# A transformer block with two attentions: ScalarE takes three small steps over from VectorE, GpSimd splits the attention values, and the order of work is written anew

## The chip, the cores and the metric

One core of a Trainium2 chip runs the whole kernel as one program. The metric is the device time of one execution in microseconds (us); lower is better. Engines are named as in the profile: PE (TensorE), PEld (its weight loads), DVE (VectorE), ACT (ScalarE), POOL (GpSimd) and SP (SyncE, which issues DMAs here). PSUM is the memory that PE writes, SBUF the one beside it.

## The reference

16 samples; each has x of 256 tokens x 256, a condition vector of 256 and a context of 256 tokens x 192. Everything is float32.

```
attn_in  = adaln(x, cond)                 # layernorm(x)*w+b, then *(1+g(cond)) + bt(cond)
x        = attn(attn_in, attn_in) + x     # 16 heads of 64, rotary q and k, softmax, @wo + bo
cross_in = adaln(x, cond)
x        = attn(cross_in, layernorm(context)) + x
h        = gelu(adaln2(x, cond) @ ff_w1 + ff_b1)
x        = h @ ff_w2 + ff_b2 + x
```

## The kernel before

The samples go through in 8 iterations of two. An iteration has four attention passes (self and cross attention of two samples that are shifted against each other), each of 8 pairs of heads: 32 pairs an iteration, 256 in all. Matrix products in reduced precision are made from two float16 parts of each operand, high = f16(a) and low = f16(a - high), in three products (high x high, high x low, low x high). The scores are multiplied in float32.

For each pair of heads there is a chain. PE fills a tile `ps_scores` (two buffers of 128 x 1024, L1193). DVE takes the negated row maxima of four blocks (L800). ACT makes four exponentials in place, each with a row sum (L927). DVE scales the four row sums by 1/1024 (L806) and takes the reciprocal (L809). ACT writes the high part of the probabilities, four blocks (L937). DVE writes the low part, four blocks (L817). SP transposes both by DMA, and PE multiplies them with the values three pairs later (L1213). The scores of pair g wait until the low part of pair g-2 is made, because they use the same buffer:

```
pe.wait_ge(probs_low, pair(b, g - 2))
```

Beside the chain, units of the next passes are made: rotary q and k (PE L1069 and L1103, DVE L753, a swap of rows by DMA, POOL L625), values (PE fills a bank, ACT L946 makes the high part, DVE L786 the low part), output projections with the residual (DVE L776), the feed-forward layer (ACT L971 with the GELU, PE L1160), and LayerNorms: DVE makes the statistics (L704 to L712), POOL the power -0.5 (L610) and the normalised rows (L584), PE transposes them into a bank (L1079), DVE applies gain and shift to two blocks of 128 x 256 from PSUM into `y_T` (L728), ACT makes the high part (L955, L959), POOL the low part (L593; L739 on DVE for the context). An iteration has 8 such norms (six `ln` and `ff`, two of the context) and 16 value tiles of 128 x 512. All of these fill three PSUM banks in turn, and PE waits before each for the step that frees the bank (`emptied_for`).

The order of work is written out by hand. `make_schedule` gives each step a moment in units of one pair, sorts all steps by it, and every engine walks through this one list and does those steps that are its own. An engine never does a later step before an earlier one, so a step that waits holds up all behind it on its engine. In `PAIR_TIME`, "recip": 1.02 means that the reciprocal of pair g is placed at 0.02 of the step of pair g+1.

Of the kernel before, what the change touches and what calls it, by code (L numbers as in the profile page):

```python
# [27 lines left out]
ALU = mybir.AluOpType  # L28
# [3 lines left out]
P = 128  # L32
# [57 lines left out]
def make_schedule():  # L90
# [3 lines left out]
    def put(moment, kind, x):  # L94
        items.append((moment % STEPS, kind, x, int(moment // STEPS)))
# [8 lines left out]
    def values(t, n, tt, half):  # L104
        put(t, "bank", ("v", n, tt, half))
        put(t + V_TIME["v high"], "v high", (n, tt, half))
        put(t + V_TIME["v low"], "v low", (n, tt, half))

# [54 lines left out]
def offset(kind, x):  # L163

    if kind == "bank":
        kind, x = x[0], (x[1] if x[0] == "lnT" else x[1:])
    if kind in ("stats", "pow", "norm", "lnT", "affine", "bias", "ln high", "ln low"):
        return {"ln": LN_IT[x[1]], "ctx": 0, "ff": -1}[x[0]]
    if kind in ("unit", "v", "parts", "rope add", "v high", "v low"):
# [50 lines left out]
def block_kernel(nc, t):  # L220

    with ExitStack() as ctx:
# [109 lines left out]
        swapped = [sem(f"swapped{i}") for i in range(SIN_SLOTS)]  # L332
        v_high_made, v_ready = sem("v_high_made"), sem("v_ready")
        scores_made, max_made, probs_made, sum_scaled, inv_made = (
# [4 lines left out]
        gelu_made = sem("gelu_made")  # L339
        sp_passed, dve_passed, pool_passed = sem("sp_passed"), sem("dve_passed"), sem("pool_passed")  # L340

        CREDIT = 96
        credited = [*x_loaded, *c_loaded, *stored, bank_filled, stats_made, moments_made, var_made, rstd_made,
                    x_hat_made, y_T_made, a_high_made, a_T_ready, ctx_T_ready, biased_made, residual_made, parts_made, roped_made,
                    *swapped, v_high_made, v_ready, scores_made, max_made, probs_made, sum_scaled, inv_made,
                    probs_high, probs_low, *turned, pv_made, o_high_made, o_T_ready, gelu_made]
# [68 lines left out]
        def emptied_for(b, w):  # L415
# [141 lines left out]
        def _(pool):  # L557
# [14 lines left out]
            def layernorm_apply(b, x):  # L572
# [13 lines left out]
                last.then_inc(x_hat_made, 1)  # L586

            def layernorm_low(b, x):

# [6 lines left out]
            def body(b, items):  # L596
                for kind, x, wrap in items:
# [19 lines left out]
                    elif kind == "rope add":  # L617
                        c = UNIT_ORDER.index(x)
                        if not there:
# [6 lines left out]
                                                in0=x_cos[c % COS_SLOTS][:], in1=swap[c % SIN_SLOTS][:],  # L626
                                                op=ALU.add).then_inc(roped_made, 1)
                    elif kind == "ln low" and x[0] != "ctx":
                        if there:
# [22 lines left out]
        def _(dve):  # L652
# [60 lines left out]

            def layernorm_affine(b, it, x):

                kind, at = x
                w = BANK_USES.index(("lnT", x))
                src = bank_of(w)
                dve.wait_ge(bank_filled, filled(b, w))
                for k, (_, rows) in enumerate(widths(kind)):  # L720
                    if kind == "ctx":
                        g, s = vec["ca_lnc_w"][0:rows, k:k + 1], vec["ca_lnc_b"][0:rows, k:k + 1]
                    else:
                        which = "2" if kind == "ff" else "1"
                        slot = at if kind == "ff" else PASSES[at][1]
                        g = gain[which][:, k, bass.ds(it * SLOTS + slot, 1)]
                        s = shift[which][:, k, bass.ds(it * SLOTS + slot, 1)]
                    last = nc.vector.tensor_scalar(y_T[0:rows, k, :], src[0:rows, k * N:(k + 1) * N], g, s,  # L728
                                                   ALU.mult, ALU.add)
                last.then_inc(y_T_made, 1)  # L730

            def context_low(b, x):
# [46 lines left out]

            def v_low(b, x):  # L780

                n, tt, half = x
                w = BANK_USES.index(("v",) + x)
                high, low = [v[n % 2][:, i, tt, half * CHUNK:(half + 1) * CHUNK] for i in range(2)]
                dve.wait_ge(v_high_made, v_no(b, x))
                nc.vector.scalar_tensor_tensor(out=low, in0=bank_of(w)[:], scalar=1.0 / W_SCALE, in1=high, op0=ALU.mult,  # L786
                                               op1=ALU.subtract).then_inc(v_ready, 1)

            def o_low(b, quad):
# [33 lines left out]
            def body(b, items):  # L823
                for kind, x, wrap in items:
                    if kind in PAIR_TIME:
# [8 lines left out]
                        elif kind == "recip" and what == "hole":  # L834
                            stand_in(dve, sum_scaled, pair(b, g))
                            stand_in(dve, inv_made, pair(b, g))
# [26 lines left out]
                    elif kind == "norm":  # L863
                        if isinstance(b, int) and b == -1 and x == ("ln", 0):
                            for i in range(FIRST_SLABS):
                                split(i)
                    elif kind == "affine":
                        if there:
                            layernorm_affine(ib, it, x)
                        else:  # L870
                            stand_in(dve, y_T_made, normed(ib, x))
                    elif kind == "ln low" and x[0] == "ctx":
# [9 lines left out]
                    elif kind == "residual":  # L882
                        if there:
                            add_residual(ib, it, x)
                        else:
                            stand_in(dve, residual_made, residual(ib, x))
                    elif kind == "v low":
                        if there:
                            v_low(ib, x)
                        else:  # L890
                            stand_in(dve, v_ready, v_no(ib, x))

# [8 lines left out]
        def _(act):  # L901
# [17 lines left out]
            def exponentials(b, g):  # L919
# [3 lines left out]
                for i in range(2):  # L923
                    for tt in range(TT):
# [15 lines left out]

            def v_high(b, x):

                n, tt, half = x
# [40 lines left out]
            def body(b, items):  # L984
                for kind, x, wrap in items:
                    if kind in PAIR_TIME:
# [8 lines left out]
                        elif kind == "exp" and what == "hole":  # L995
                            stand_in(act, probs_made, pair(b, g))
                        elif kind == "probs high" and what == "run":
                            split_high(b, g)
# [14 lines left out]
                    elif kind == "split":  # L1013
                        if isinstance(b, int) and b == 0:
                            split(x)
                    elif kind == "v high":
                        if there:
                            v_high(ib, x)
                        else:
                            stand_in(act, v_high_made, v_no(ib, x))  # L1020
                    elif kind == "ln high":
# [253 lines left out]
```

## Time and profile before

| | us |
|---|---|
| median of 3 runs (lowest, highest) | 1759.25 (1753.46, 1764.6) |
| the profiled execution, its own time | 1762.04 |
| its span in the profile | 1758.8 |
| busy DVE, PE, ACT, POOL | 1526.8, 1482.4, 1199.4, 635.7 |

The time of the profiled execution is 3.2 us more than its span. Busy times count each moment once, also where two instructions of an engine overlap. The mean of a group of instructions is the full duration of one, so consecutive instructions can start closer together than their durations say.

### The profile page before, as it was taken

Reading aid. Unit: us, or ns where it says so; the run is one execution under the profiler, and the core shown is the slowest. Engines: PE = TensorE matmul, PEld = TensorE weight load, DVE = VectorE, ACT = ScalarE, POOL = GpSimd, SP = SyncE. Lnnn points to the kernel's source line nnn. Section 1 sums busy time; section 2 is a strip of 40 time slices with the busy share of each in tenths; the row PEclk is TensorE's granted clock in tenths of the full one; section 3 lists DMA queues with packets and bytes.
Section 4 is the critical chain, followed back from the end, with each engine's and each line's share of the span. In section 5 each row is a group of like instructions: output and inputs, shape, how many; then the busy total and the mean of one; then the engine's idle time right before and its main releaser. Section 6 shows DMA issues by size and latency. Waiting matters only on the chain. (4 is left out here: it accounts for less than half of the span.)

```text
span 1758.8 us, 38646 instructions
## 1 busy us (share of the span) xinstructions
PE 1482.4 (84%) x11874; PEld 1030.7 (59%) x11874; DVE 1526.8 (87%) x3162; ACT 1199.4 (68%) x3607; POOL 635.7 (36%) x551
## 2 busy tenths in 40 slices
PE   1658789989898988989898988989889898998875
PEld 1335556657575655657565665757566565756554
DVE  2587998999989999999999999899989999998651
ACT  1264767777686867768686776868677777878371
POOL 2405244343424433343434424342443334332401
PEclk9869999999999999999999999999999999999877
DMA  6273675656565565655666565656656565565441
GB/s 206 86 166 98 144 141 123 146 131 139 126 145 130 125 128 134 141 128 136 128 143 133 131 140 127 136 133 141 130 129 135 132 140 129 127 151 120 91 86 29
DMA packets 597154, 228.00 MB, mean 130 GB/s; under 512 B 545600, under 2 KB 562896, under 8 KB 596432
## 3 DMA queue, kind: packets, MB, share of 16 engines
q1 hardware_dynamic: 587792, 220.29, 56.6%
q10 hardware_dynamic: 9152, 5.13, 1.1%
q8 instruction: 106, 1.74, 0.4%
q14 instruction: 104, 0.85, 0.2%
HBM read 19.82 MB, written 4.19 MB: 14 GB/s over the span
## 5 line engine op out<-in xcount | busy, mean ns | idle before, releaser
L937 ACT ACTIVATE probs<-ps_scores,row_inv 128x256 f16<-128x256 f32 x1024 | 401.8, 476 | 313.5 <-DVE row_inv L809 310.9
L927 ACT ACTIVATE ps_scores<-ps_scores,neg_max 128x256 f32<-128x256 f32 x1024 | 458.4, 450 | 80.8 <-DVE neg_max L800 79.5
L817 DVE SCALAR_TENSOR_TENSOR probs<-ps_scores,row_inv,probs 128x256 f16<-128x256 f32 x1024 | 422.8, 475 | 30.1 <-ACT probs L937 26.8
L1193 PE MATMUL ps_scores<-k_T,q_T 64*128 64x256 f32 x2048 | 304.8, 417 | 167.9 <-DVE probs L817 154.0
L1193 PEld LDWEIGHTS ps_scores<-k_T,q_T 64*128 64x128 f32 x2048 | 186.2, 193 | 242.3 <-DVE probs L817 158.0
L800 DVE TENSOR_REDUCE neg_max<-ps_scores 128x4 f32<-128x1024 f32 x256 | 311.2, 1216 | 8.9 <-PE ps_scores L1193 8.9
L610 POOL TENSOR_TENSOR rstd<-var_eps,minus_half 128x2 f32<-128x2 f32 x64 | 47.6, 744 | 595.1 <-DVE var_eps L712 595.1
L1213 PE MATMUL ps_o<-turned_space,v 128*64 128x256 f16 x3072 | 232.2, 290 | 13.8 <-DMA turned_space<-probs 6.9
L1213 PEld LDWEIGHTS ps_o<-turned_space,v 128*64 128x64 f16 x3072 | 156.7, 114 | 108.0 <-issue 76.8
L927 ACT ACTIVATION_READ_ACCUMULATOR ps_scores<-ps_scores,neg_max 128x1 f32 x1024 | 212.9, 208 | 0.0
L625 POOL TENSOR_TENSOR q_T<-x_cos,swap 128x512 f32<-128x512 f32 x128 | 162.3, 1268 | 76.9 <-DMA swap<-x_sin 63.4
L625 POOL TENSOR_TENSOR k_T<-x_cos,swap 128x512 f32<-128x512 f32 x128 | 162.5, 1269 | 61.2 <-DMA swap<-x_sin 54.0
L806 DVE TENSOR_SCALAR row_sum<-row_sum 128x4 f32<-128x4 f32 x256 | 97.6, 381 | 38.1 <-ACT ps_scores L927 35.2
L1160 PE MATMUL bank<-w,h_T 128*128 128x256 f32 x512 | 120.4, 389 | 2.4 <-ACT h_T L971 2.1
L946 ACT ACTIVATE v<-bank 128x512 f16<-128x512 f32 x128 | 77.1, 610 | 56.0 <-PE bank L1069 37.4
L593 POOL TENSOR_TENSOR ln_T_low<-y_T,ln_T_high 128x512 f16<-128x512 f32 x32 | 37.1, 1158 | 215.2 <-ACT ln_T_high L955 193.1
L753 DVE TENSOR_TENSOR x_cos<-bank,rope_cos_q 128x512 f32<-128x512 f32 x128 | 88.6, 692 | 22.8 <-PE bank L1069 9.6
L1160 PEld LDWEIGHTS bank<-w,h_T 128*128 128x128 f32 x512 | 96.7, 194 | 18.8 <-issue 3.3
L753 DVE TENSOR_TENSOR x_cos<-bank,rope_cos_k 128x512 f32<-128x512 f32 x128 | 88.5, 692 | 21.0 <-PE bank L1069 7.3
L981 ACT ACTIVATE o_parts<-ps_o 128x512 f16<-128x512 f32 x128 | 78.7, 615 | 35.9 <-PE ps_o L1213 34.2
L1069 PE MATMUL bank<-w_ca_o_high,o_parts 128*128 128x256 f16 x512 | 95.4, 284 | 1.6 <-DVE o_parts L794 1.5
L1069 PE MATMUL bank<-ln_T_high,w_sa_q_high 128*128 128x256 f16 x256 | 71.5, 279 | 22.2 <-DVE v L786 16.9
(122 smaller groups left out, 3194.0 us busy)
## 6 DMA issues: line engine op xcount, KB each, us to landing
swap<-x_sin SPq DMA_DIRECT2D x512, 128.0 KB, 2.1
x_in<-in_x SPq DMA_DIRECT2D x16, 256.0 KB, 2.8
turned_space<-probs SPq DMA_TRANSPOSE x256, 4.4
out<-x_res ACTq DMA_DIRECT2D x16, 256.0 KB, 3.1
c_in<-in_ctx SPq DMA_DIRECT2D x16, 192.0 KB, 2.7
v<-in_L_xcond_sa_wq SPq DMA_DIRECT2D x1, 1024.0 KB, 9.8
h_T<-in_L_xcond_sa_wkv SPq DMA_DIRECT2D x1, 1024.0 KB, 11.3
turned_space<-in_L_xcond_sa_wkv SPq DMA_DIRECT2D x1, 1024.0 KB, 13.4
```

The costliest lines, as they stand in the source:

```text
L625: nc.gpsimd.tensor_tensor(out=qk_T[part][:, 2 * u:2 * u + 2, :].rearrange("p a n -> p (a n)"), in0=x_cos[c % COS_SLOTS][:], in1=swap[c % S ...
L753: last = nc.vector.tensor_tensor(out=dst[:].rearrange("p (a n) -> p a n", a=2), in0=src, in1=table[part][:].unsqueeze(1).broadcast_to([P, ...
L800: nc.vector.tensor_reduce(out=neg_max[:, g % NP, :], in_=ps_scores[g % 2][:].rearrange("p (a m) -> p a m", m=N), axis=AX.X, op=ALU.max, ne ...
L806: nc.vector.tensor_scalar(row_sum[:, g % NP, :], row_sum[:, g % NP, :], 1.0 / P_SCALE, None, ALU.mult).then_inc(sum_scaled, 1)
L817: last = nc.vector.scalar_tensor_tensor(out=probs_16[j][:, 1, a * N:(a + 1) * N], in0=ps_scores[j][:, a * N:(a + 1) * N], scalar=row_inv[: ...
L927: last = nc.scalar.activation(block, block, ACT.Exp, bias=neg_max[:, j, a:a + 1], accum_out=row_sum[:, j, a:a + 1])
L937: last = nc.scalar.activation(probs_16[j][:, 0, a * N:(a + 1) * N], ps_scores[j][:, a * N:(a + 1) * N], ACT.Copy, scale=row_inv[:, j, a:a ...
L981: nc.scalar.activation(o_T[0][:, 2 * q:2 * q + 2, :].rearrange("p a n -> p (a n)"), ps_o[:], ACT.Copy, scale=1.0 / P_SCALE).then_inc(o_hig ...
L1069: mm = nc.tensor.matmul(dst, stationary[a], moving[b], start=first and i == 0, stop=last and i == len(TERMS) - 1)
L1160: last = nc.tensor.matmul(dst[:, tt * D:(tt + 1) * D], h_T[:, m, tt * P:(tt + 1) * P], w_2[:, m, :], start=m == tiles[0], stop=m == tiles[-1])
L1193: last = nc.tensor.matmul(ps_scores[g % 2][:, at:at + N], q[rows, s, tt * P:(tt + 1) * P], k[rows, s, :], start=True, stop=True)
L1213: last = nc.tensor.matmul(ps_o[rows, col:col + N], v[n % 2][:, vi, m, head:head + DH], p_T[pi][:, i, :, m, :], start=m == 0 and j == 0, st ...
```

## The change

Three steps leave DVE for ACT or POOL, and the moments in the tables are new.

- The scaling of the row sums is an ACT instruction behind the exponentials of the same pair (after a wait for these); DVE keeps the reciprocal.
- Gain and shift of the norms are two ACT instructions (Identity, with a scale and a bias per partition). They also wait for the low part of the norm before, which reads `y_T`.
- A value tile is copied whole by ACT into one of two new float32 tiles `v_whole`, which frees its bank; POOL makes the high part from it by a copy and the low part by a subtraction. The copy waits until the low part of two tiles before is made.

```diff
-PAIR_TIME = {"step": 0, "max": 0.2, "exp": 0.64, "recip": 1.02, "probs high": 1.03, "probs low": 1.31, "turn": 1.5,
-             "pv": 3.08}
+PAIR_TIME = {"step": 0, "max": 0.24, "exp": 0.61, "recip": 1.11, "probs high": 1.03, "probs low": 1.31, "turn": 1.19,
+             "pv": 3.04}
-UNIT_TIME = {"unit": 0.96, "parts": 1.1, "rope add": 3.43}
-NORM_TIME = {"stats": 0.5, "pow": 0.5, "norm": 0.6, "lnT": 2.49, "affine": 2.56, "bias": 2.01, "ln high": 3.48,
+UNIT_TIME = {"unit": 0.96, "parts": 1.21, "rope add": 3.48}
+NORM_TIME = {"stats": 0.5, "pow": 0.86, "norm": 1.35, "lnT": 2.49, "affine": 2.76, "bias": 2.58, "ln high": 3.48,
              "ln low": 3.57}
-V_TIME = {"v high": 0.08, "v low": 0.4}
+V_TIME = {"v copy": 0.02, "v high": 0.6, "v low": 0.78}
-EVEN_TIME = {"wo": [1.5, 3.38], "ln": 0, "ff": 3.27, "v": [4.02, 4.37, 5.98, 6.98], "hidden": [7.43, 8.03, 8.14,
-             9.4], "out": [9.24, 10.73], "store": 11.02}
-ODD_TIME = {"wo": [3.78, 4.52], "ctx": 0.04, "ln": 4.3, "v": [5.06, 6, 6.8, 7.96]}
+EVEN_TIME = {"wo": [1.5, 3.38], "ln": 0.06, "ff": 2.99, "v": [4.62, 4.88, 6.69, 6.99], "hidden": [7.17, 8, 8.07,
+             9.12], "out": [9.97, 10.57], "store": 11.02}
+ODD_TIME = {"wo": [3.82, 4.52], "ctx": 0, "ln": 4.26, "v": [5.08, 5.6, 6.94, 7.8]}
...
+        v_whole = sb("v_whole", [P, 2, CHUNK])
...
             if u[0] == "v":
-                return v_ready, v_no(b, u[1:])
+                return v_copied, v_no(b, u[1:])
...
+            def v_high(b, x):
+                n, tt, half = x
+                pool.wait_ge(v_copied, v_no(b, x))
+                pool.sem_inc(pool_passed, 1)
+                nc.gpsimd.tensor_copy(v[n % 2][:, 0, tt, half * CHUNK:(half + 1) * CHUNK],
+                                      v_whole[:, V_ORDER.index(x) % 2, :]).then_inc(v_high_made, 1)
+            def v_low(b, x):
+                n, tt, half = x
+                high, low = [v[n % 2][:, i, tt, half * CHUNK:(half + 1) * CHUNK] for i in range(2)]
+                pool.wait_ge(v_high_made, v_no(b, x))
+                nc.gpsimd.tensor_tensor(out=low, in0=v_whole[:, V_ORDER.index(x) % 2, :], in1=high,
+                                        op=ALU.subtract).then_inc(v_ready, 1)
...
             def row_inverse(b, g):
-                dve.wait_ge(probs_made, pair(b, g))
-                nc.vector.tensor_scalar(row_sum[:, g % NP, :], row_sum[:, g % NP, :], 1.0 / P_SCALE, None,
-                                        ALU.mult).then_inc(sum_scaled, 1)
                 dve.wait_ge(sum_scaled, pair(b, g))
...
                 last.then_inc(probs_made, 1)
+                act.wait_ge(probs_made, pair(b, g))
+                nc.scalar.activation(row_sum[:, j, :], row_sum[:, j, :], ACT.Copy,
+                                     scale=1.0 / P_SCALE).then_inc(sum_scaled, 1)
...
-                nc.scalar.activation(v[n % 2][:, 0, tt, half * CHUNK:(half + 1) * CHUNK], bank_of(w)[:],
-                                     ACT.Copy, scale=1.0 / W_SCALE).then_inc(v_high_made, 1)
+                act.wait_ge(v_ready, v_no(b, x) - 2)
+                nc.scalar.activation(v_whole[:, V_ORDER.index(x) % 2, :], bank_of(w)[:], ACT.Copy,
+                                     scale=1.0 / W_SCALE).then_inc(v_copied, 1)
+            def layernorm_affine(b, it, x):
...
+                act.wait_ge(bank_filled, filled(b, w))
+                n = NORMS.index(x)
+                act.wait_ge(*operand_ready(b - (0 if n else 1), NORMS[n - 1]))
...
+                    last = nc.scalar.activation(y_T[0:rows, k, :], src[0:rows, k * N:(k + 1) * N], ACT.Identity,
+                                                bias=s, scale=g)
+                last.then_inc(y_T_made, 1)
```

## Rows read from the trace of the kernel before

**Rows 1.** The page, part 1: busy time of each engine over the whole span.

```profile
span 1758.8 us, 38646 instructions
...
PE 1482.4 (84%) x11874; PEld 1030.7 (59%) x11874; DVE 1526.8 (87%) x3162; ACT 1199.4 (68%) x3607; POOL 635.7 (36%) x551
```

**Rows 2.** Busy time in six stretches of 200 us: first and sum. Last: clock, DMA, GB/s.

```profile
300.00:500.00 200.00, 178.97 (x1482) 125.08 (x1480) 187.56 (x392) 147.70 (x450) 78.44 (x68) 0.99 0.61 135
...
sum 1200.00, PE 1071.51 PEld 747.31 DVE 1122.61 ACT 881.54 POOL 470.40; mean PE 178.59 PEld 124.55 DVE 187.10 ACT 146.92 POOL 78.40
```

**Rows 3.** Waits in 300 to 1500 us: total, times, longest.

```profile
ACT probs L937 <- DVE row_inv L809: 247.8, 160, 3.5
...
PE ps_scores L1193 <- DVE probs L817: 93.0, 91, 2.2
ACT ps_scores L927 <- DVE neg_max L800: 62.1, 107, 0.9
...
PEld bank L1069 <- DVE v L786: 25.4, 18, 1.9
```

**Rows 4.** Groups of DVE instructions, 300 to 1500 us: busy, mean ns, idle before.

```profile
L800 DVE TENSOR_REDUCE neg_max<-ps_scores 128x4 f32<-128x1024 f32 x191 | 232.0, 1215 | 0.6 <-PE ps_scores L1193 0.6
L806 DVE TENSOR_SCALAR row_sum<-row_sum 128x4 f32<-128x4 f32 x192 | 76.7, 400 | 24.2 <-ACT ps_scores L927 21.7 <-issue 2.5
...
L786 DVE SCALAR_TENSOR_TENSOR v<-bank,v 128x512 f16<-128x512 f32 x96 | 65.3, 680 | 0.0
...
L728 DVE TENSOR_SCALAR y_T<-bank,gain,shift 128x256 f32<-128x256 f32 x72 | 35.5, 535 | 0.0
...
L728 DVE TENSOR_SCALAR y_T<-bank,vec_ca_lnc_w,vec_ca_lnc_b 128x256 f32<-128x256 f32 (+1 forms) x24 | 11.7, 531 | 0.0
```

**Rows 5.** Single lines of DVE, 300 to 1500 us: shortest, median, longest ns.

```profile
L806 DVE TENSOR_SCALAR row_sum<-row_sum x192: 156/161/1257, 301.9 to 1499.8; 128x4 f32<-128x4 f32 x192
...
L817 DVE SCALAR_TENSOR_TENSOR probs<-ps_scores,row_inv,probs x764: 472/475/485, 305.3 to 1498.8; 128x256 f16<-128x256 f32 x191
```

**Rows 6.** Timeline of POOL, then of DVE, around 332 us: start, us.

```profile
331.84 1.26 POOL L641 TENSOR_TENSOR x_res<-x_res,bias_cross 128x512 f32<-128x512 f32 x1
...
331.33 0.68 DVE L786 SCALAR_TENSOR_TENSOR v<-bank,v 128x512 f16<-128x512 f32 x1
331.93 1.20 DVE L806 TENSOR_SCALAR row_sum<-row_sum 128x4 f32<-128x4 f32 x1
333.17 0.18 DVE L809 RECIPROCAL row_inv<-row_sum 128x4 f32<-128x4 f32 x1
```

**Rows 7.** Groups of ACT instructions, 300 to 1500 us.

```profile
L937 ACT ACTIVATE probs<-ps_scores,row_inv 128x256 f16<-128x256 f32 x764 | 299.8, 476 | 249.4 <-DVE row_inv L809 247.8 <-DMA turned_space<-probs 1.6
...
L946 ACT ACTIVATE v<-bank 128x512 f16<-128x512 f32 x96 | 57.8, 613 | 0.7 <-PE bank L1123 0.2
L971 ACT ACTIVATE h_T<-bank,ff_b 128x256 f32<-128x256 f32 x90 | 37.1, 500 | 0.3
```

**Rows 8.** Timeline of ACT, 1690 to 1716 us, where little but the chain is left.

```profile
1692.20 0.47 ACT L927 ACTIVATE ps_scores<-ps_scores,neg_max 128x256 f32<-128x256 f32 x1
...
1693.90 0.24 ACT L927 ACTIVATION_READ_ACCUMULATOR ps_scores<-ps_scores,neg_max 128x1 f32 x1
1694.60 1.57 ACT L937 ACTIVATE probs<-ps_scores,row_inv 128x256 f16<-128x256 f32 x4 [0.45 <-DVE row_inv L809]
...
1711.59 0.45 ACT L927 ACTIVATE ps_scores<-ps_scores,neg_max 128x256 f32<-128x256 f32 x1 [0.36 <-DVE neg_max L800]
```

**Rows 9.** Timeline of DVE in the same stretch.

```profile
1694.18 0.17 DVE L806 TENSOR_SCALAR row_sum<-row_sum 128x4 f32<-128x4 f32 x1 [0.16 <-ACT ps_scores L927]
1694.38 0.18 DVE L809 RECIPROCAL row_inv<-row_sum 128x4 f32<-128x4 f32 x1
```

**Rows 10.** Groups of POOL instructions, 300 to 1500 us.

```profile
L625 POOL TENSOR_TENSOR k_T<-x_cos,swap 128x512 f32<-128x512 f32 x96 | 121.9, 1270 | 35.0 <-DMA swap<-x_sin 35.0
...
L593 POOL TENSOR_TENSOR ln_T_low<-y_T,ln_T_high 128x512 f16<-128x512 f32 x24 | 27.8, 1159 | 172.5 <-ACT ln_T_high L955 172.5
```

More of the change, by code:

```diff
@@ L105, in values @@
         put(t, "bank", ("v", n, tt, half))
-        put(t + V_TIME["v high"], "v high", (n, tt, half))
-        put(t + V_TIME["v low"], "v low", (n, tt, half))
+        for kind, lag in V_TIME.items():
+            put(t + lag, kind, (n, tt, half))
     def output(t, x):
@@ L168, in offset @@
         return {"ln": LN_IT[x[1]], "ctx": 0, "ff": -1}[x[0]]
-    if kind in ("unit", "v", "parts", "rope add", "v high", "v low"):
+    if kind in ("unit", "v", "parts", "rope add", "v copy", "v high", "v low"):
         return MAKE_IT[x[0]]
@@ L332, in block_kernel @@
         swapped = [sem(f"swapped{i}") for i in range(SIN_SLOTS)]
-        v_high_made, v_ready = sem("v_high_made"), sem("v_ready")
+        v_copied, v_high_made, v_ready = sem("v_copied"), sem("v_high_made"), sem("v_ready")
         scores_made, max_made, probs_made, sum_scaled, inv_made = (
@@ L339, in block_kernel @@
         gelu_made = sem("gelu_made")
-        sp_passed, dve_passed, pool_passed = sem("sp_passed"), sem("dve_passed"), sem("pool_passed")
+        sp_passed, dve_passed, pool_passed, act_passed = (
+            sem("sp_passed"), sem("dve_passed"), sem("pool_passed"), sem("act_passed"))
         CREDIT = 96
@@ L344, in block_kernel @@
                     x_hat_made, y_T_made, a_high_made, a_T_ready, ctx_T_ready, biased_made, residual_made, parts_made, roped_made,
-                    *swapped, v_high_made, v_ready, scores_made, max_made, probs_made, sum_scaled, inv_made,
+                    *swapped, v_copied, v_high_made, v_ready, scores_made, max_made, probs_made, sum_scaled, inv_made,
                     probs_high, probs_low, *turned, pv_made, o_high_made, o_T_ready, gelu_made]
@@ L627, in body @@
                                                 op=ALU.add).then_inc(roped_made, 1)
+                    elif kind == "v high":
+                        if there:
+                            v_high(ib, x)
+                        else:
+                            stand_in(pool, v_high_made, v_no(ib, x))
+                    elif kind == "v low":
+                        if there:
+                            v_low(ib, x)
+                        else:
+                            stand_in(pool, v_ready, v_no(ib, x))
                     elif kind == "ln low" and x[0] != "ctx":
@@ L712, in layernorm_stats @@
                 nc.vector.tensor_scalar(var_eps[j][:], moments[j][:, :, 1], EPS, None, ALU.add).then_inc(var_made, 1)
[L714 to L730, printed above, removed]
             def context_low(b, x):
@@ L778, in add_residual @@
                                                op1=ALU.add).then_inc(residual_made, 1)
[L780 to L787, printed above, removed]
             def o_low(b, quad):
@@ L834, in body @@
                         elif kind == "recip" and what == "hole":
-                            stand_in(dve, sum_scaled, pair(b, g))
                             stand_in(dve, inv_made, pair(b, g))
@@ L866, in body @@
                                 split(i)
[L867 to L871, printed above, removed]
                     elif kind == "ln low" and x[0] == "ctx":
@@ L886, in body @@
                             stand_in(dve, residual_made, residual(ib, x))
[L887 to L891, printed above, removed]
             body(-1, SCHEDULE)
@@ L939, in split_high, with v_copy @@
                 last.then_inc(probs_high, 1)
-            def v_high(b, x):
-                n, tt, half = x
+            def v_copy(b, x):
                 w = BANK_USES.index(("v",) + x)
                 act.wait_ge(bank_filled, filled(b, w))
-                nc.scalar.activation(v[n % 2][:, 0, tt, half * CHUNK:(half + 1) * CHUNK], bank_of(w)[:],
-                                     ACT.Copy, scale=1.0 / W_SCALE).then_inc(v_high_made, 1)
+                act.wait_ge(v_ready, v_no(b, x) - 2)
+                nc.scalar.activation(v_whole[:, V_ORDER.index(x) % 2, :], bank_of(w)[:], ACT.Copy,
+                                     scale=1.0 / W_SCALE).then_inc(v_copied, 1)
+            def layernorm_affine(b, it, x):
+                kind, at = x
+                w = BANK_USES.index(("lnT", x))
+                src = bank_of(w)
+                act.wait_ge(bank_filled, filled(b, w))
+                n = NORMS.index(x)
+                act.wait_ge(*operand_ready(b - (0 if n else 1), NORMS[n - 1]))
+                act.sem_inc(act_passed, 1)
+                for k, (_, rows) in enumerate(widths(kind)):
+                    if kind == "ctx":
+                        g, s = vec["ca_lnc_w"][0:rows, k:k + 1], vec["ca_lnc_b"][0:rows, k:k + 1]
+                    else:
+                        which = "2" if kind == "ff" else "1"
+                        slot = at if kind == "ff" else PASSES[at][1]
+                        g = gain[which][:, k, bass.ds(it * SLOTS + slot, 1)]
+                        s = shift[which][:, k, bass.ds(it * SLOTS + slot, 1)]
+                    last = nc.scalar.activation(y_T[0:rows, k, :], src[0:rows, k * N:(k + 1) * N], ACT.Identity,
+                                                bias=s, scale=g)
+                last.then_inc(y_T_made, 1)
             def layernorm_high(b, x):
@@ L996, in body @@
                             stand_in(act, probs_made, pair(b, g))
+                            stand_in(act, sum_scaled, pair(b, g))
                         elif kind == "probs high" and what == "run":
@@ L1015, in body @@
                             split(x)
-                    elif kind == "v high":
+                    elif kind == "v copy":
                         if there:
-                            v_high(ib, x)
+                            v_copy(ib, x)
                         else:
-                            stand_in(act, v_high_made, v_no(ib, x))
+                            stand_in(act, v_copied, v_no(ib, x))
+                    elif kind == "affine":
+                        if there:
+                            layernorm_affine(ib, it, x)
+                        else:
+                            stand_in(act, y_T_made, normed(ib, x))
                     elif kind == "ln high":
```

## The prediction

> **What bounds the kernel now.** I read the page's busy times first. DVE is busy 87% of the span and PE 84% [rows 1], but these shares mix the middle with a start and an end in which little runs. So the second view is the table of stretches from 300 to 1500 us, which leaves both out [rows 2]. In these 1200 us lie 191 row maxima and 192 scalings of row sums [rows 4], that is 191.5 pairs, so one pair takes 1200 / 191.5 = 6.27 us. Divided by the same 191.5, the sums of [rows 2] are 5.86 us of DVE a pair, 5.60 of PE, 4.60 of ACT and 2.46 of POOL. DVE is full but for 0.40 us; PE, second, lies only 0.26 us below DVE. That is the most important number here: whatever is taken from DVE, no more than 6.27 - 5.60 = 0.67 us a pair can be won, since PE's work is not touched. The clock doesn't help either: it is at 0.99 of its upper level of 2.4 GHz already [rows 2].
>
> The third view, the waits, shows that DVE is what the others wait for: ACT stands 247.8 us before the high parts until DVE has the reciprocal, 62.1 us before the exponentials until DVE has the maxima, and PE 93.0 us before the scores until DVE has the low part [rows 3]. PE's last wait is 93.0 / 191.5 = 0.49 us of the 0.67 that PE is idle in a pair. So a lighter DVE shortens the wait that ends last before PE, and the change goes at the right engine.
>
> **What leaves DVE.** (1) Row sums: 76.7 us in the stretch, 0.40 us a pair [rows 4]. The view of single lines shows why so small an instruction (128 x 4) costs 400 ns in the mean: its median is 161, its longest 1257 [rows 5]. The timeline has such a long one: it starts at 331.93, just after a POOL addition began at 331.84, and ends at 333.13, as that one does at 333.10 [rows 6]. It was held until POOL was through. 76.7 us are 192 x 0.161 of work and 46 us of being held, all of it between exponentials and reciprocal, where ACT waits. (2) Low part of the values: 96 in the stretch [rows 4]. The next instruction starts 0.60 us after one [rows 6], which makes 96 x 0.60 / 191.5 = 0.30 us a pair. (3) Gain and shift: 72 + 24 instructions [rows 4] of 0.535 us, less the same overlap of 0.08, make 96 x 0.455 / 191.5 = 0.23 us. In all 0.93 us; DVE comes down from 5.86 to 4.93 us a pair.
>
> The Trainium skill (SBUF — State Buffer, "Who interferes with whom") has the rule behind (1): a tensor_scalar in a two-port mode and a GpSimd instruction exclude each other for the whole length of the one that came first. By that rule, as in the row, the 46 us disappear with the instruction, so it changes no term of the sum.
>
> **What ACT gets.** The scaling of 128 x 4 has no row on ACT. Its nearest rows are the reading of an accumulator, 0.24 us [rows 8], and an activation of 128 x 256, 0.476 us [rows 7]; I take 0.24, since four columns are nearer to one than to 256, and keep 0 to 0.48 for the range. Gain and shift: two activations from PSUM of 128 x 256 with a bias per partition take 0.500 us each [rows 7], less an overlap of 0.08 as between those of DVE; 96 x 0.42 / 191.5 = 0.21 us a pair. The copy of a value tile has the size and source of the high part that it replaces, 0.613 us [rows 7], so nothing. ACT goes from 4.60 to 5.05 us a pair. The new activations are an Identity, which is in no row; the nearest bounds are nothing at all and two table loads around each norm. ACT copies stand between exponentials without a load, and I take nothing.
>
> ACT's own chain matters more than its load. At the end of the trace, with little else running, the exponentials start at 1692.20, the accumulator is read by 1694.14 and the high part runs from 1694.60 to 1696.17 [rows 8]: 3.97 us, of which 0.46 is the way over DVE, two instructions of 0.17 and 0.18 with about 0.04 around each [rows 9]. New: 0.04 + 0.24 on ACT + 0.04 + 0.18 on DVE + 0.04 = 0.54, so 0.08 longer (between -0.15 and +0.3 by the bounds above). Without the chain's 3.51 us of busy time ACT has 4.60 - 3.51 = 1.09 us of other work a pair. One in-order pass is then 3.97 + 0.08 + 1.09 + 0.21 = 5.35 us a pair if none of the other work falls into the gap of 0.54. That is still under PE's 5.60. By the new moments the norms' two activations stand between the exponentials (0.61) and the high part (1.03), that is in a gap where ACT waits anyway.
>
> **What POOL gets.** A low part has the form of L593, 1.16 us [rows 10]. The copy for the high part reads one input; I take 1.16 too, at most 1.27 as for two float32 inputs [rows 10], at least half of 1.16. 96 x 2.32 / 191.5 = 1.16 us a pair, so POOL has 3.62 us, 60% of a pair of 6 us. It is hidden: the values are used a pass later, and POOL stands 172.5 / 24 = 7.2 us before the low parts of the norms [rows 10]. If POOL were late the price would be ACT's, whose copy waits for the low part of two tiles before.
>
> Against this change speaks the Trainium skill (Perfetto Trace Analysis, "Optimizing Scalar/DVE Operations"): GpSimd and DVE share a port, so moving work between them might not help. The trace bears this out only for the scaling that leaves: the low parts of the probabilities, four a pair, all last 472 to 485 ns while POOL is busy 39% of the time [rows 2, 5].
>
> **Banks, waits and the order.** A value bank is now free after ACT's copy and no longer after DVE's low part, for which PE's queue waited 25.4 us in the stretch [rows 3]; that is part of PE's idle time, not a second gain. The new waits on ACT (the copy for a bank and a low part, the norm for a bank and the norm before) have exponentials and high parts behind them, for which DVE, SP and PE wait. The high part of a value, now placed at +0.08, waited 0.7 us in 96 times [rows 7], so I take nothing for +0.02. On SP the transposition (now 0.19 of a step) comes before the swap of rows (0.21); both still go out after what they need, and POOL's addition, 2.3 pairs later, has room for it. The other moments I take as neutral.
>
> **The sum.** After the change the fullest engine is PE with 5.60 us a pair; ACT's chain follows with 5.35, DVE with 4.93. No engine reaches its own sum in this fixed order: DVE, the fullest before, needed 6.27 us for 5.86, a factor of 1.07. With the same factor PE's 5.60 become 5.99, a gain of 0.28 us a pair. A second reading agrees: at the end of the trace four pairs take 1711.59 - 1692.20 = 19.39 us, 4.85 each [rows 8], 0.58 above 3.97 + 0.30 for ACT's copy of the output; 5.35 + 0.58 = 5.93. Of 256 pairs I count 245 at this rate. Start and end stay. 245 x 0.28 = 69 us, so the profiled time of 1762 becomes 1693; the median of the runs is 2.8 us below the profiled one, hence 1690 us.
>
> **Rivals.**
> - *PE closes up almost wholly.* With 3% idle a pair takes 5.77 us, 0.50 less: 1640 us. For it speaks that DVE gets more slack (5.99 - 4.93 = 1.06) than any engine of the three had; against it, ACT's chain at 5.35 is close. 0.17.
> - *ACT takes over.* Its 24 new or changed steps for banks in an iteration (8 norms, 16 values; 0.75 a pair) wait 0.3 us each, and the scaling costs its upper bound: the pair takes 6.15 us, 0.12 less, 1730 us. For it: these steps now stand before the chain on its engine. Against it: the 0.7 us above. 0.19.
> - *Slower: ACT waits for PE's banks.* One mechanism: ACT reaches a norm or a value before PE has filled the bank and holds back the high part, DVE and the next scores. ACT has 6.27 - 5.35 = 0.92 us a pair to spare, so it decides from 0.92 / 0.75 = 1.2 us a step. At 1.4 us a pair takes 6.40, 0.13 more: 1791 us. 0.06. (Two table loads a norm would be a like price, and end there too.)
> - *Nothing comes of it.* POOL runs late, or its added 1.16 us meet DVE after all: each of DVE's then some 12 instructions a pair held for 0.08 us gives the 0.93 us back, and the time is 1755 us. Against it: the even durations of the low parts [rows 5]. 0.08. (This is where the warning of the Trainium skill, Perfetto Trace Analysis, would lead.)
>
> The forecast has 0.50, from 1665 to 1720 us: the factor between 1.05 and 1.09, the scaling's and the chain's bounds. To hold 8 in 10, the range takes in most of both neighbours: 1645 to 1740. A measurement of this kernel can tell about 1% from no change. Faster by over 1% are the first three cases, 0.86; within 1% 0.08; slower 0.06.
>
> **What would show it.** Per pair in the middle: about 6.0 us, PE 5.6 busy and the fullest, DVE 4.9, ACT 5.0 to 5.1, POOL about 3.6. No instruction of DVE with a spread such as L806 has. ACT's wait for the reciprocal down from 1.3 us a pair to under 1, PE's wait for the low part about halved. The scaling near 0.24 us. No more table loads than 61. I would be wrong if ACT waited long for banks or if POOL's new steps made ACT's copy wait; the waits view would then name the norm or the value line on ACT.

## The result and the profile after

The changed kernel takes 1660.11 us in the median of 4 runs (1657.69 to 1661.29), the kernel before 1757.99 us in 4 runs. The ratio is 0.944, 95% interval 0.941 to 0.947: 98 us faster, where 69 were forecast. The profiled execution has a span of 1655.2 us.

The page of the kernel after, part 1, answers to [rows 1]; the sum of the same six stretches from 300 to 1500 us answers to [rows 2].

```profile
span 1655.2 us, 39171 instructions
...
PE 1454.5 (88%) x11874; PEld 1026.9 (62%) x11874; DVE 1313.7 (79%) x2650; ACT 1300.1 (79%) x3991; POOL 853.7 (52%) x807
```

```profile
sum 1200.00, PE 1129.75 PEld 802.28 DVE 1033.94 ACT 1030.71 POOL 678.89; mean PE 188.29 PEld 133.71 DVE 172.32 ACT 171.79 POOL 113.15
```

The groups below count 207 reciprocals and 206 scalings in these 1200 us, so 206.5 pairs and 5.81 us a pair (6.27 before). Divided by 206.5 the sums are 5.47 us of PE, 5.01 of DVE, 4.99 of ACT and 3.29 of POOL a pair. DVE and ACT now carry the same load, and both stand well below PE. That PE has 5.47 and not 5.60 for the same matmuls is a warning about busy times of PE: the ends of matmuls are modelled, and the clock enters. The granted clock was 0.98 to 1.00 of the 2.4 GHz level in the six stretches before and is 0.99 to 1.00 here; where it is lower, as in two kernels below, the same matmuls sum to more: 5.67 us a pair at 0.97 (values_back), 6.00 at 0.92 to 0.95 (parts_late_plain). No run separates the two reasons.

Waits of the kernel after in 300 to 1500 us, which answer to [rows 3]:

```profile
ACT probs L927 <- DVE row_inv L807: 86.4, 79, 2.2
DVE row_inv L807 <- ACT row_sum L918: 79.6, 89, 2.0
...
PE ps_scores L1210 <- DVE probs L815: 46.8, 52, 2.7
ACT ps_scores L914 <- DVE neg_max L801: 45.8, 101, 0.9
...
DVE x_cos L763 <- DMA swap<-x_sin: 18.9, 36, 1.1
```

ACT's wait for the reciprocal fell from 1.29 to 0.42 us a pair, and DVE now waits as often for ACT's scaling. PE's wait for the low part fell from 0.49 to 0.23. No wait of PE for a value's low part is left. The last line is new: DVE's rotary products wait for a swap of rows to be done with the buffer that they write. The groups of instructions that are new or that say something new, same stretch, first ACT:

```profile
L936 ACT ACTIVATE v_whole<-bank 128x512 f32<-128x512 f32 x104 | 58.9, 592 | 9.9 <-PE bank L1086 8.5 <-issue 1.4
...
L918 ACT ACTIVATE row_sum<-row_sum 128x4 f32<-128x4 f32 x206 | 42.3, 205 | 6.5
L956 ACT ACTIVATE y_T<-bank,shift,gain 128x256 f32<-128x256 f32 x76 | 38.7, 561 | 3.4 <-issue 2.2
```

Then POOL:

```profile
L603 POOL TENSOR_TENSOR v<-v_whole,v 128x512 f16<-128x512 f32 x104 | 120.2, 1156 | 6.3
L595 POOL CAST v<-v_whole 128x512 f16<-128x512 f32 x104 | 63.3, 609 | 30.0 <-ACT v_whole L936 30.0
```

And DVE:

```profile
L807 DVE RECIPROCAL row_inv<-row_sum 128x4 f32<-128x4 f32 x207 | 36.4, 176 | 84.7 <-ACT row_sum L918 79.6 <-issue 1.7
...
L749 DVE TENSOR_TENSOR ctx_T_low<-y_T,ctx_T_high 128x256 f16<-128x256 f32 x12 | 10.3, 862 | 0.0
```

The scaling has 205 ns on ACT (400 on DVE before), and POOL's copy 609 ns. ACT stood 9.9 us in all before the 104 copies of a value, 8.5 of them for the bank, so the rival in which ACT stands before empty banks did not come about.

### The profile page after: what moved, and what is told of

It is laid out like the page before. It is cut to its first block and busy times, and to the rows that moved or that the text cites. A ratio compares the mean times of both kernels' runs of the same rounds, so it can differ in the third digit from the quotient of the medians.

```text
span 1655.2 us, 39171 instructions
## 1 busy us (share of the span) xinstructions
PE 1454.5 (88%) x11874; PEld 1026.9 (62%) x11874; DVE 1313.7 (79%) x2650; ACT 1300.1 (79%) x3991; POOL 853.7 (52%) x807
## 5 line engine op out<-in xcount | busy, mean ns | idle before, releaser
L914 ACT ACTIVATION_READ_ACCUMULATOR ps_scores<-ps_scores,neg_max 128x1 f32 x1024 | 218.8, 214 | 0.0
L603 POOL TENSOR_TENSOR v<-v_whole,v 128x512 f16<-128x512 f32 x128 | 147.9, 1156 | 7.9
L807 DVE RECIPROCAL row_inv<-row_sum 128x4 f32<-128x4 f32 x256 | 45.0, 176 | 106.2 <-ACT row_sum L918 100.6
L936 ACT ACTIVATE v_whole<-bank 128x512 f32<-128x512 f32 x128 | 72.8, 592 | 56.5 <-PE bank L1086 43.9
L786 DVE SCALAR_TENSOR_TENSOR x_res<-bank,x_res 128x512 f32<-128x512 f32 x80 | 55.1, 688 | 63.7 <-PE bank L1177 48.4
L595 POOL CAST v<-v_whole 128x512 f16<-128x512 f32 x128 | 77.9, 609 | 40.9 <-ACT v_whole L936 40.9
```

Source lines behind the costliest of these rows:

```text
L595: nc.gpsimd.tensor_copy(v[n % 2][:, 0, tt, half * CHUNK:(half + 1) * CHUNK], v_whole[:, V_ORDER.index(x) % 2, :]).then_inc(v_high_made, 1)
L603: nc.gpsimd.tensor_tensor(out=low, in0=v_whole[:, V_ORDER.index(x) % 2, :], in1=high, op=ALU.subtract).then_inc(v_ready, 1)
L914: last = nc.scalar.activation(block, block, ACT.Exp, bias=neg_max[:, j, a:a + 1], accum_out=row_sum[:, j, a:a + 1])
```

## The experiments

All times are medians; ratios are to the kernel before, run on the same chip.

**Undoing one part each.** Four kernels: the new moments on the old division of work, and the changed kernel with one of the three parts put back.

```diff
# moments_alone: the kernel before with
+PAIR_TIME, UNIT_TIME, NORM_TIME, EVEN_TIME, ODD_TIME of the kernel after
# sums_on_dve: the kernel after with
-                nc.scalar.activation(row_sum[:, j, :], row_sum[:, j, :], ACT.Copy, scale=1.0 / P_SCALE)
+                nc.vector.tensor_scalar(row_sum[:, g % NP, :], row_sum[:, g % NP, :], 1.0 / P_SCALE, None, ALU.mult)
# norms_on_dve: the kernel after with gain and shift by
-                    nc.scalar.activation(..., ACT.Identity, bias=s, scale=g)
+                    nc.vector.tensor_scalar(..., g, s, ALU.mult, ALU.add)
# values_back: the kernel after with v high on ACT from the bank at +0.08, v low on DVE from the bank at +0.4
-                return v_copied, v_no(b, u[1:])
+                return v_ready, v_no(b, u[1:])
```

> The kernel before with the new moments only, every step on its old engine. If the gain comes from the work taken off DVE, the fullest engine is still DVE with 5.86 us a pair, and the time stays at 1758 us, give or take 15. Rival, the moments do much of it: 1725 us or less. Third: moments made for another division of the work hurt, 1775 us or more.

Measured: 1797.7 us, ratio 1.023 (1.019 to 1.027). The new moments by themselves lose 39 us. The third case holds.

> The changed kernel with the scaling of the row sums back on DVE. Theory: held by POOL's instructions, which now fill 57% of the time and not 39%, the scaling lasts 0.5 us in the mean instead of 0.40; DVE has 5.5 us a pair and passes PE, and the reciprocal comes later for ACT: about 5.95 us a pair, 1695 us. Rival, only the instruction's own 0.16 us counts: DVE stays under PE, 1660 to 1668 us.

Measured: 1687.7 us, 0.959 (0.956 to 0.963), 28 us above the changed kernel: the theory's direction and roughly its size (35), but not its reason. The single line of the scaling on DVE in this kernel, 300 to 1500 us:

```profile
L807 DVE TENSOR_SCALAR row_sum<-row_sum x201: 156/163/1204, 304.0 to 1495.2; 128x4 f32<-128x4 f32 x101
```

It is held again, up to 1.2 us, but its mean is 315 ns, less than before and not 0.5 us, though POOL is busier. POOL's share of the time does not decide it alone: in moments_alone, too, the mean fell, to 333 ns from the 400 before, with POOL 38% busy as against 39%. What changed in both is where the order puts the scaling beside POOL's instructions.

> The changed kernel with gain and shift of the norms back on DVE. Theory, PE is the fullest engine: DVE goes from 5.0 to 5.23 us a pair, still under PE's 5.47, ACT loses 0.2; the time moves by less than 10 us, 1655 to 1672. Rival, DVE still sets the pace: 0.23 us a pair, 56 us more, 1716 us. Rival, ACT sets the pace: 0.2 us a pair less, 1615 us.

Measured: 1661.1 us, 0.945 (0.941 to 0.948), no difference from the changed kernel (0.944). By the sums of the stretches DVE has 0.17 us a pair more (5.18) and ACT 0.21 less (4.79). This part of the change bought nothing, and 0.2 us of load taken off ACT is not a gain by itself.

> The changed kernel with the values as before: high part on ACT and low part on DVE, bank free after both. Theory, PE is the fullest: DVE 5.3 us a pair, PE waits some 0.15 us a pair more for banks and low parts, 1680 to 1695 us. Rival, DVE sets the pace: 0.30 us a pair, 73 us more, 1733 us. Rival, POOL's new work hurts: less than 1655 us.

Measured: 1724.6 us, 0.981 (0.978 to 0.985), 64 us above the changed kernel: about twice what the theory expected, and near the 73 of the rival in which DVE sets the pace. One of its waits points to another reason:

```profile
PE bank L1074 <- DVE v L770: 48.0, 30, 2.8
```

**The base of the other seven.** In this kernel and in the seven after it the probabilities go from `probs_16` to `turned_space` by a plain DMA copy of the same size, so they are not transposed; every wait and every product is kept.

```diff
-                sp.dma_start_transpose(probs_T[j].rearrange("p i a n -> p (i a) n"),
+                sp.dma_start(probs_T[j].rearrange("p i a n -> p (i a n)"),
```

> The changed kernel with a plain DMA copy in place of the transposing one (the probabilities are not transposed; sizes, waits and the products are the same). It is the base for the further variants, which all copy plainly. The products waited little for the transposition, so I expect 1650 to 1662 us. If the transposing DMA held back the swaps of rows on the same queue: below 1645 us.

Measured: 1651.6 us, 0.938 (0.935 to 0.942). The copy changes 9 us, and DVE's wait for the swaps of rows (18.9 us in 36 times in the changed kernel) is gone with it. Variants of the changed kernel are compared with this one.

**Which engine sets the pace.** One variant leaves the factor 1024 and with it the scaling out, which takes 0.2 us a pair off the path over ACT; the other leaves the third product (low part of the output times high part of the weights) out of the output projections, which takes matmuls off PE.

```diff
# no_scaling_plain
-P_SCALE = 1024.0
+P_SCALE = 1.0
-                nc.scalar.activation(row_sum[:, j, :], row_sum[:, j, :], ACT.Copy, scale=1.0 / P_SCALE)
-                dve.wait_ge(sum_scaled, pair(b, g))
+                dve.wait_ge(probs_made, pair(b, g))
# light_pe_plain: in fill_wo
-                       [a[:, m, :] for a in w_o[kind]], m == tiles[0], m == tiles[-1])
+                       [a[:, m, :] for a in w_o[kind]], m == tiles[0], m == tiles[-1], TERMS[:2])
```

> The changed kernel (plain copy) without the factor 1024 in the probabilities: no scaling of the row sums on any engine, the reciprocal waits for the exponentials directly. ACT loses 0.20 us a pair and the chain from exponentials to high part some 0.25. If PE sets the pace alone: within 10 us of its base. If the chain over ACT sets it together with PE: 0.1 to 0.2 us a pair less, 25 to 50 us below its base.

Measured: 1609.7 us, 0.915 (0.912 to 0.918), 42 us below its base and the lowest time measured here.

> The changed kernel (plain copy) without the third product (low part of the output times high part of the weights) in the output projections. PE loses 8 x 8 matmuls of 256 columns an iteration, 64 x 0.107 = 6.8 us, 0.21 us a pair. If PE sets the pace: 52 us below its base. If the chain over ACT and DVE sets it: within 10 us of its base. Both near their limit: between.

Measured: 1645.6 us, 0.933 (0.930 to 0.937), 6 us below its base; the intervals of the two ratios overlap. The sum of the stretches for no_scaling_plain and then light_pe_plain:

```profile
sum 1200.00, PE 1154.56 PEld 823.21 DVE 1048.08 ACT 1011.33 POOL 684.59; mean PE 192.43 PEld 137.20 DVE 174.68 ACT 168.56 POOL 114.10
```

```profile
sum 1200.00, PE 1099.90 PEld 768.26 DVE 1032.88 ACT 1034.29 POOL 677.64; mean PE 183.32 PEld 128.04 DVE 172.15 ACT 172.38 POOL 112.94
```

PE has the same work in the first and goes up to 96% busy; in the second it only becomes idler (92%), and its wait for the low part grows from 51.0 us in the base to 66.8. The matmuls left out are the 0.21 us a pair of the expectation, but PE's sum falls only from 5.47 to 5.33, by 0.14, at a granted clock of 0.98 in the first four stretches, where the base has 0.99 to 1.00. Even 0.14 us a pair would be 34 us of time if PE set the pace. So PE, the fullest engine, does not set it. That it is not ACT's load as such either, norms_on_dve has shown: the 0.2 us count where they stand between the exponentials and the reciprocal. A stretch of ACT and of DVE in the changed kernel shows a path that goes through there:

```profile
811.15 0.47 ACT L914 ACTIVATE ps_scores<-ps_scores,neg_max 128x256 f32<-128x256 f32 x1
...
814.74 1.57 ACT L927 ACTIVATE probs<-ps_scores,row_inv 128x256 f16<-128x256 f32 x4 [1.39 <-DVE row_inv L807]
...
817.18 0.45 ACT L914 ACTIVATE ps_scores<-ps_scores,neg_max 128x256 f32<-128x256 f32 x1 [0.38 <-DVE neg_max L801]
...
819.14 0.21 ACT L918 ACTIVATE row_sum<-row_sum 128x4 f32<-128x4 f32 x1
...
822.11 0.45 ACT L914 ACTIVATE ps_scores<-ps_scores,neg_max 128x256 f32<-128x256 f32 x1 [0.26 <-DVE neg_max L801]
...
827.76 0.49 ACT L914 ACTIVATE ps_scores<-ps_scores,neg_max 128x256 f32<-128x256 f32 x1
```

```profile
813.27 0.76 DVE L732 BATCH_NORM_STATS2 stats<-x_res 128x6 f32<-128x256 f32 x2
...
819.38 0.18 DVE L807 RECIPROCAL row_inv<-row_sum 128x4 f32<-128x4 f32 x1
819.65 0.69 DVE L763 TENSOR_TENSOR x_cos<-bank,rope_cos_q 128x512 f32<-128x512 f32 x1
820.26 0.68 DVE L763 TENSOR_TENSOR x_sin<-bank,rope_sin_q 128x512 f32<-128x512 f32 x1
820.86 1.22 DVE L801 TENSOR_REDUCE neg_max<-ps_scores 128x4 f32<-128x1024 f32 x1
...
825.19 0.69 DVE L763 TENSOR_TENSOR x_cos<-bank,rope_cos_k 128x512 f32<-128x512 f32 x1 [0.70 <-DMA swap<-x_sin]
```

The exponentials end in the scaling, this releases DVE's reciprocal, behind it in DVE's order stand the rotary products and the maxima of the next pair, and these release the next exponentials. That is a loop of 822.11 - 817.18 = 4.93 us through two engines, neither of which is full. Whatever else slips between its members makes it longer: the pair before took 817.18 - 811.15 = 6.03 us, with a norm's statistics on DVE ahead of the reciprocal and ACT waiting 1.39 us for it; the pair after took 827.76 - 822.11 = 5.65 us, with DVE waiting 0.70 us for a swap. That this loop sets the pace in the mean, 5.81 us, is argued from these pairs and from no_scaling_plain; no run shows it by itself, and the exponentials waited for the maxima in only 101 of 206 pairs.

**What the loss in values_back is made of.** Two variants split what values_back had put together.

```diff
# late_bank_plain: POOL keeps the split, the bank is free only after it
-                return v_copied, v_no(b, u[1:])
+                return v_ready, v_no(b, u[1:])
# low_on_dve_plain: the bank is free after the copy, the low part moves back
-                nc.gpsimd.tensor_tensor(out=low, in0=v_whole[:, V_ORDER.index(x) % 2, :], in1=high,
+                nc.vector.tensor_tensor(out=low, in0=v_whole[:, V_ORDER.index(x) % 2, :], in1=high,
```

> The changed kernel (plain copy), but PE may fill a value's bank again only when POOL has made the low part. With the values back on their old engines the kernel had lost 64 us, and PE had waited 48 us of 1200 for banks held by the low part of a value. If it was the bank that was freed late: 40 us or more above its base here too, though DVE has no more work. If it was DVE's work: within 10 us of its base.

Measured: 1759.6 us, ratio 1.000 (0.998 to 1.002), 108 us above its base. No engine has more instructions, and as much time is lost as the whole change had won. Not all of it need be the wait: the granted clock is 0.96 to 0.97 of the 2.4 GHz level in the six stretches, against 0.99 to 1.00 in the base, and PE's same matmuls sum to 5.64 us a pair and not 5.47. The first stretch of this kernel, then of the base:

```profile
300.00:500.00 200.00, 180.50 (x1479) 126.34 (x1479) 160.48 (x329) 161.67 (x498) 104.92 (x100) 0.97 0.35 135
```

```profile
300.00:500.00 200.00, 187.97 (x1580) 133.56 (x1578) 170.97 (x352) 168.49 (x526) 111.47 (x106) 0.99 0.37 142
```

One of its waits:

```profile
PE bank L1086 <- POOL v L603: 53.3, 35, 3.4
```

> The changed kernel (plain copy) with the low part of the values on DVE, from the float32 copy, at its new moment: the bank is freed early as in the changed kernel, but DVE has its 0.3 us a pair again. If the early bank was the gain: within 15 us of 1652. If DVE's work was: 70 us above it. DVE now reads two operands in SBUF; if POOL holds it as it held the scaling, the low part lasts over 0.9 us in the mean and its spread shows that.

Measured: 1684.3 us, 0.958 (0.955 to 0.962), 33 us above its base: between the two cases. The low part on DVE:

```profile
L782 DVE TENSOR_TENSOR v<-v_whole,v x100: 674/692/1780, 314.0 to 1478.5; 128x512 f16<-128x512 f32 x100
```

Its mean in the groups is 874 ns against 680 from PSUM [rows 4]. DVE has 1077.14 us of work in 201.5 pairs here, 5.35 a pair, and in values_back 1042.11 in 195 pairs, 5.34, by their sums of stretches and their counts of maxima and reciprocals. With the same load of DVE, the kernel that frees the bank early loses 33 us against its base and the one that frees it late 64. So at the new moments some 33 us hang on DVE's work and some 31 on what else differs between the two: the late bank above all, but also POOL's copy, the moments of the value steps and a clock of 0.97 in values_back and 0.98 to 1.00 here. These are losses on the way back, not gains over the kernel before; the next runs show the difference.

**One part alone, the loop shortened, and the old moments.**

```diff
# sums_alone_plain: the kernel before with the row sums scaled on ACT, nothing else
# parts_late_plain: the kernel after with
-UNIT_TIME = {"unit": 0.96, "parts": 1.21, "rope add": 3.48}
+UNIT_TIME = {"unit": 0.96, "parts": 1.33, "rope add": 3.48}
# old_moments_plain: the kernel after with the tables of before and
+V_TIME = {"v copy": 0.08, "v high": 0.4, "v low": 0.41}
```

> The kernel before (with the plain copy, which alone was worth 9 us on the changed kernel) with the scaling of the row sums on ACT and nothing else. Theory, the held scaling counts in full where DVE and the path to ACT set the pace: 0.3 to 0.4 us a pair, 1660 to 1685 us. Rival, only the 0.16 us of work count: 1710 to 1720 us. Rival, the longer way over ACT eats it: 1740 us or more.

Measured: 1675.3 us, 0.953 (0.950 to 0.957). Against the kernel before it is 81 us faster; if the plain copy is worth 9 us here too, which was not measured, 72 of them are the row sums'. The whole change on the same plain copy (after_plain, 1651.6 us, ratio 0.938) is only 24 us faster than this: the values, the norms and all the new moments together bring no more than that. The parts do not add up, for putting the row sums back in sums_on_dve cost only 28 us. Its sum of stretches has 202.5 pairs (203 maxima, 202 reciprocals):

```profile
sum 1200.00, PE 1122.61 PEld 786.75 DVE 1107.25 ACT 974.18 POOL 492.73; mean PE 187.10 PEld 131.12 DVE 184.54 ACT 162.36 POOL 82.12
```

DVE goes from 5.86 to 5.47 us a pair, 0.39 less, where the prediction had 0.40, and the pair from 6.27 to 5.93. PE's wait for the bank of a value whose low part DVE makes, in the kernel before, then in moments_alone, then here:

```profile
PE bank L1069 <- DVE v L786: 17.8, 18, 1.4
```

```profile
PE bank L1069 <- DVE v L786: 54.6, 28, 3.2
```

```profile
PE bank L1069 <- DVE v L786: 3.9, 12, 0.3
```

By these waits the late bank costs little in the old order and much in the new one. The early bank is something that the new moments need, and not a gain of 31 us over the kernel before.

> The changed kernel (plain copy) with the two rotary products of DVE at 1.33 and not 1.21 of a step, that is behind row maxima and low part and no longer between reciprocal and row maxima. If the loop exponentials, scaling, reciprocal, rotary products, maxima, exponentials sets the pace (4.93 us where nothing else enters), taking 1.2 us out of it lets ACT go on after its high part: 0.1 to 0.3 us a pair less, 1580 to 1630 us. If the low part and the scores two pairs on set the pace, nothing or some us more.

Measured: 1971.6 us, 1.120 (1.115 to 1.125), 320 us slower than its base. Two of its waits:

```profile
DVE neg_max L801 <- PE ps_scores L1210: 221.5, 101, 6.5
...
PE bank L1086 <- DVE x_sin L763: 125.6, 66, 2.3
```

The rotary products also free a PSUM bank. Done later, they hold PE before its next bank; the scores stand behind that in PE's order, and the maxima wait for them. The granted clock is also lower, 0.92 to 0.95 in the six stretches. This variant could not test the loop, because it made another one.

> The changed kernel (plain copy) with the moments of before (the copy of a value at +0.08, POOL's high and low part at +0.4). If the moments are only an order that must fit loosely: within 15 us of 1652. If the new division needs its own moments, as the old one lost 39 us with the new ones: 1690 us or more.

Measured: 1693.6 us, 0.964 (0.960 to 0.967), 42 us above its base. The new division needs its own moments, as the old one did: each loses about 40 us with those of the other.

## Why the prediction was right, and where it was off

**What bounds the kernel.** That DVE's work and the waits for it set the pace before was right: the row sums alone gave 72 to 81 us. That PE's 5.60 us a pair limits the gain was not refuted as a number, since the lowest time here is still 1200 / 211.5 = 5.67 us a pair (no_scaling_plain), but it was wrong as a mechanism. The sum itself is not fixed: it shrinks to 5.47 and 5.46 (1154.56 / 211.5). And PE doesn't set the pace: 0.14 us a pair less for it gave 6 us, where 34 would have followed.

**What leaves DVE.** 0.93 us was forecast, 5.86 - 5.01 = 0.85 came. Some 0.03 of the rest is L749, 12 times 862 ns and not 415, and gain and shift were worth 0.17 in norms_on_dve and not 0.23. The row sums were read rightly, the instruction held by POOL included.

**What ACT gets.** 4.99 us against 5.05. The scaling took 0.205 and not 0.24. A norm's instruction took 0.561 us and not 0.500, with a scale and a bias per partition each. Identity brought no table load. The edit taken as a plain gain for DVE, the norms, was worth nothing in time.

**What POOL gets.** 3.29 us against 3.62; the copy took 0.609 us, half of the 1.16 that I took, at its lower bound. It was hidden.

**Banks, waits and the order.** I counted the earlier free bank as "part of PE's idle time, not a second gain". For the step from the kernel before the runs do not contradict this: PE waited 17.8 us there, and all but 24 us of the gain comes without the early bank. What I missed is that the new moments lean on it: at these, the late bank costs some 31 us in values_back and up to 108 in late_bank_plain. "The other moments I take as neutral" is wrong: 42 us hang on them, though in a kernel whose division changes they are no separate gain. And for the swaps of rows behind the transposition I looked only at POOL's addition; DVE's next rotary products waited 18.9 us for them, and with the plain copy neither this wait nor 9 us of the time is there.

**The sum.** The 1660 us lie in the stated range of 1645 to 1740, but outside the forecast's own 1665 to 1720: the range holds because it took in most of both neighbouring cases, and that much of its being right is luck. The term that was off is "With the same factor PE's 5.60 become 5.99": the factor stayed what it had been (5.81 / 5.47 = 1.06, where I had 1.07), but it is no property of PE. The pair took 5.81 us, 0.46 less and not 0.28, and 245 x 0.46 = 113 us is somewhat more than the 98 measured, so the start and the end gave some of it back. Of the second reading, 5.93 by ACT's chain, the place, a path over ACT, fits the runs and the size was close: it counted ACT's high part in the loop, where in the stretch above the loop goes over DVE's rotary products and maxima. How much each step adds to the 4.93 to make 5.81 in the mean was not settled.

**The rivals.** "PE closes up almost wholly" came nearer in time than the forecast's centre, by another mechanism: PE is 94% busy because the others feed it faster. "ACT takes over" was right about the engine whose path matters, and wrong about its price. The slower case and "nothing comes of it" didn't occur; but late_bank_plain shows what the latter would look like, by a bank and not by POOL's speed.

## What to carry to other kernels

The engine with the highest busy share need not set the pace: look for the loop that goes through several engines and their written order, and test it by taking 0.2 us off each candidate. A small instruction between two engines that wait for each other can be worth far more than its median duration: 256 times 0.161 us are 41 us, and the row sums brought 72 to 81, because the scaling was often held; look at its spread. Before a step is moved, ask what it frees: a PSUM bank released only after POOL had split the values, and not after ACT's copy, cost 108 us in this order, and two rotary products that free a bank, placed 0.12 of a step later, cost 320. And undoing a part does not tell what it brought: at its own moments the row sums alone gave all but 24 us.

## What the runs showed of the hardware

DVE's subtraction of two SBUF tiles is held by POOL where they meet: `ctx_T_low` took 862 ns in the mean in the changed kernel and 415 in the kernel before, with the same code, while the neighbouring one of 64 partitions stayed at 419. The single line, then the timeline of POOL and that of DVE around one of them:

```profile
L749 DVE TENSOR_TENSOR ctx_T_low<-y_T,ctx_T_high x12: 757/811/1261, 390.5 to 1420.0; 128x256 f16<-128x256 f32 x12
```

```profile
389.88 1.27 POOL L643 TENSOR_TENSOR k_T<-x_cos,swap 128x512 f32<-128x512 f32 x1 [4.64 <-DMA swap<-x_sin]
```

```profile
390.54 0.89 DVE L749 TENSOR_TENSOR ctx_T_low<-y_T,ctx_T_high 128x256 f16<-128x256 f32 x1
```

It starts inside POOL's addition, which ends at 391.15, and ends 0.28 us after that. Whether they meet is a matter of the order: the same instruction took 416 ns in the mean in after_plain and 1251 in sums_on_dve. I had forecast that no instruction of DVE would have such a spread. The Trainium skill (SBUF — State Buffer, "Who interferes with whom") says that a DVE instruction with two SBUF inputs contends with a GpSimd instruction that reads SBUF, and one with a single SBUF input outside the two-port modes doesn't. The traces agree on both: 862 ns here, and 1780 at the longest for the low part of the values from SBUF in low_on_dve_plain, against an even 473 to 485 for the low parts of the probabilities in this kernel, which read one operand in PSUM, with POOL 57% busy.
